# Which tiles of a graph layer are multiplied as plain float32, and which as a split into two parts

### What does this kernel compute?

```python
def _normalize_adj(adj):
    deg = jnp.sum(adj, axis=-1)
    dinv = jnp.power(deg + EPS, -0.5)
    return dinv[:, :, None] * adj * dinv[:, None, :]

def _gcn(x, adj_norm, W, b, act):
    z = jnp.einsum('bij,bjf->bif', adj_norm, x)
    z = jnp.einsum('bif,fo->bio', z, W) + b
    return act(z) if act is not None else z

h = _gcn(x, adj_norm, W1, b1, jax.nn.relu) + x
h = _gcn(h, adj_norm, W2, b2, jax.nn.relu) + h
x = _gcn(h, adj_norm, W3, b3, None) + h
# then, for each graph
h = jnp.einsum('bnd,ed->bne', x, W_w) + W_b
e = jnp.einsum('bjl,bkl->bjk', h @ A, h)
e = e + jnp.swapaxes(e, 1, 2)
attention = jax.nn.softmax(jnp.where(adj > 0, e, NEG), axis=1) * adj
h_prime = jax.nn.relu(jnp.einsum('bij,bjk->bik', attention, h))
coeff = jnp.concatenate([x, h_prime], axis=-1) @ gate_w + gate_b
out = coeff * x + (1.0 - coeff) * h_prime
```

### What was edited?

In the first layer tiles 1, 4, 7 and 10 are plain instead of 1, 4, 7, 9 and 11; in the second layer tile 9 and in the third layer tile 6, the only plain ones there, become split. Everything that follows from the list (which units have their parts made, and which ring buffer each takes) is derived from it.

```diff
-NATIVE = ((1, 4, 7, 9, 11), (9,), (6,))
+NATIVE = ((1, 4, 7, 10), (), ())
 SPLIT_TILES = [(layer, p) for layer in range(L) for p in range(T) if ORDER[layer][p] not in NATIVE[layer]]
 SPLIT_UNIT = [t not in NATIVE[layer] for layer, t, _ in UNITS]
```

### Where does the old version spend its time?

How to read it: one execution, slowest core, us unless ns; L and a number is a source line. 1 busy time by engine, 2 the same in 40 slices (tenths; PEclk the granted TensorE clock), 3 DMA queues, 4 the chain that set the end, 5 groups by cost and what they waited for, 6 DMA issues and landing times.

```text
span 2194.2 us, 26760 instructions
## 1 busy us (share of the span) xinstructions
PE 2121.2 (97%) x8450; PEld 1476.4 (67%) x8450; DVE 1797.9 (82%) x2737; ACT 1643.5 (75%) x2559; POOL 570.6 (26%) x209
## 2 busy tenths in 40 slices
PE   1999999999999999999999999999999999999997
PEld 0477657776577766787667766677656876578754
DVE  5498788888889879897898978988789887889854
ACT  4488775987769877698767977689776897746674
POOL 0001650016400262012710137001460016500263
PEclk9999999999999999999999999999999999999999
DMA  9433585436844377443874438643486335820101
GB/s 274 139 125 125 134 195 150 144 116 157 194 138 159 118 158 194 137 146 101 181 173 150 152 94 193 173 151 128 118 193 177 126 125 136 192 76 1 39 13 45
DMA packets 357723, 303.86 MB, mean 138 GB/s; under 512 B 25680, under 2 KB 316624, under 8 KB 357584
## 3 DMA queue, kind: packets, MB, share of 16 engines
q1 hardware_dynamic: 330288, 269.64, 46.0%
q10 hardware_dynamic: 27296, 32.52, 5.4%
HBM read 276.89 MB, written 25.17 MB: 138 GB/s over the span
## 4 chain that ended last, share of the span: by engine, by line
PE 83%; ACT 9%; DVE 4%; issue 2%; DMA 1%; SPq 1%; ACTq 0%; DVEq 0%
PE ps_z L1136 20%; PE ps_z L1025 10%; PE ps_z L1027 10%; PE ps_z L1029 10%; PE ps_z L1017 7%; PE ps_e L1117 5%; PE ps_e L1119 5%; PE ps_e L1121 5%; ACT a_hi L575 4%; PE ps_e L1041 4%; ACT deg_rows L524 3%; PE ps_z L1285 2%; PE ps_z L1103 1%; PE ps_e L1091 1%; PE ps_z L1092 1%
## 5 line engine op out<-in xcount | busy, mean ns | idle before, releaser
L814 DVE TENSOR_TENSOR a_lo<-adj_t,a_hi 128x1024 fp32r<-128x1024 f32 x574 | 687.0, 1225 | 59.2 <-ACT a_hi L575 57.2
L575 ACT ACTIVATE a_hi<-adj_t 128x1024 fp32r<-128x1024 f32 x542 | 559.0, 1051 | 138.7 <-PE ps_z L1029 132.7
L1172 POOL TENSOR_TENSOR prob<-prob,adj_t 128x2048 f32<-128x2048 f32 (+1 forms) x120 | 460.6, 3839 | 220.9 <-ACT prob L691 220.9
L1136 PE MATMUL ps_z<-prob,h_norm 128*128 128x512 f32 x1024 | 458.0, 592 | 3.7 <-DVE prob L964 3.7
L1025 PE MATMUL ps_z<-a_hi,xs_lo 128*128 128x512 f32 x1268 | 426.8, 418 | 6.0 <-DVE a_lo L814 6.0
L1027 PE MATMUL ps_z<-a_hi,xs_hi 128*128 128x512 f32 x1268 | 392.4, 391 | 0.0
L1029 PE MATMUL ps_z<-a_lo,xs_hi 128*128 128x512 f32 x1268 | 390.9, 389 | 0.0
L1161 POOL TENSOR_TENSOR feat<-feat,bias 128x512 f32<-128x512 f32 x32 | 65.3, 2041 | 1127.2 <-DVE xs_lo L799 1127.2
L1136 PEld LDWEIGHTS ps_z<-prob,h_norm 128*128 128x128 f32 x1024 | 193.0, 189 | 206.7 <-issue 198.2
L745 DVE STREAM_TRANSPOSE adj_t<-stage 128x1024 f32<-128x1024 f32 x224 | 269.3, 1228 | 20.0 <-POOL prob L1172 13.3
L1025 PEld LDWEIGHTS ps_z<-a_hi,xs_lo 128*128 128x128 f32 x1268 | 227.2, 189 | 81.7 <-issue 47.3
(11 more groups left out here) (100 smaller groups left out, 2105.7 us busy)
## 6 DMA issues: line engine op xcount, KB each, us to landing
stage<-in_adj_dram SPq DMA_DIRECT2D x896, 128.0 KB, 3.3
deg_rows<-in_adj_dram SPq DMA_DIRECT2D x194, 512.0 KB, 3.9
deg_rows<-in_adj_dram ACTq DMA_DIRECT2D x30, 512.0 KB, 4.0
first<-in_adj_dram SPq DMA_DIRECT2D x32, 256.0 KB, 14.3
first<-in_adj_dram ACTq DMA_DIRECT2D x32, 256.0 KB, 13.4
x_dram<-feat SPq DMA_DIRECT2D x32, 256.0 KB, 2.4
feat<-in_x_dram SPq DMA_DIRECT2D x60, 128.0 KB, 3.8
h_dram<-h_rows SPq DMA_DIRECT2D x40, 192.0 KB, 2.1
```

The lines of the kernel that those rows point to most:

```text
L575: nc.scalar.activation(a_hi[BUFFER[u]][:], half_columns(t, h), ACT.Copy).then_inc(s_hi_act, 1)
L814: nc.vector.tensor_tensor(a_lo[BUFFER[u]][:], half_columns(t, h), a_hi[BUFFER[u]][:].bitcast(F32), ALU.subtract).then_inc(s_lo, 1)
L1136: last = nc.tensor.matmul(ps_z[g], h_norm[t % 2][:], natural(prob[t % RINGC][:], g), start=t == 0, stop=t == T - 1)
L1172: nc.gpsimd.tensor_tensor(r, r, adj_t[:, t, cols], ALU.mult).then_inc(s_prob, 1)
```

### How long did it take before?

| what | us |
|---|---|
| time, median of 3 runs (2195.84 to 2200.52) | 2196.54 |
| the profiled execution | 2196.04 |
| its span | 2194.2 |
| TensorE (PE) busy in it | 2121.2 (97%) |
| VectorE (DVE) busy | 1797.9 (82%) |
| ScalarE (ACT) busy | 1643.5 (75%) |
| chain that ended last: PE, ACT, DVE | 83%, 9%, 4% |
| `a_hi` by ScalarE, L575, 542 of them, mean of one | 1.051 |
| `a_lo` by VectorE, L814, 574 of them, mean of one | 1.225 |
| PE idle before L1025 for `a_lo`, whole run, 15 times | 6.0 |

### Did it help?

| what | before | after |
|---|---|---|
| time, median of 4 runs, us | 2198.12 | 2217.79 (2216.96 to 2221.82) |
| span of the profiled execution, us | 2194.2 | 2215.8 |
| PE idle before L1025 for `a_lo`, whole run | 6.0 us, 15 times | 22.5 us, 49 times |

A forecast was written before the change was run, and what follows sets the result against it. TensorE was taken as busy almost throughout, with ScalarE lacking idle time in the second and third layer. Six graphs at 2.4 us (14.4), the first's 3.1 and the last's -2.1 gave +15 us: 2211 us, range 2201 to 2219.

The forecast's parts named there:

- TensorE's gain: Each tile turned from plain to split saves 0.71 us of TensorE, 2.72 us a tile in place of 3.43.
- The first layer: First layer of a graph: ScalarE has idle time there, so TensorE's saving counts, -0.7 us.
- The strongest other way: ScalarE's and VectorE's lead suffices, TensorE alone counts: 23 tiles bring 16 us less, 2180 us; faster by over 0.2% had 0.1.
- The third layer: TensorE already waits at 989.01 behind the plain tile, so all 1.9 us of ScalarE's added a_hi shows.
- The second layer: ScalarE has no idle time; its 1.9 us delay exceeds a 0.7 us lead, so the layer grows 1.2 us.
- the smallest lead: Second layer, unit at 943.30: its a_lo is ready 0.7 us ahead of use; delayed 1.9 us, it comes 1.2 late.
- The last graph: Last graph, without row sums: bound by TensorE, so it becomes shorter, -2.1 us.
- The first graph: First graph, two more split tiles and no first layer's saving: 3.1 us longer.

### Why was the prediction right, and which of its terms were off?

**The cause.** The prediction was 2211 us, 15 more than before, with 0.82 on slower. The change makes the kernel slower by 0.93% (2198.12 to 2217.79 us) because in the second and third layer ScalarE has no time for the `a_hi` parts that a split tile needs. Each tile turned from plain to split adds two roundings of about 0.95 us there. In both layers ScalarE has no gap from soon after the layer's start on (27.00 of 27 us in the second layer of the fourth graph). Its busy time in the two layers of that graph rose by 2.0 and 1.9 us (42.55 to 44.54, 44.60 to 46.51), its idle time at their start stayed, and the layers grew by 1.8 to 1.9 us each. With ScalarE's row sums of the next graph cut short, and nothing else changed, the same change was a gain of 5 us (2188.61 to 2183.56), though VectorE still had its further `a_lo` and TensorE its further split units. Done in the two layers alone it cost 26 us (2223.0 against 2197.23), in the first layer alone it gained 4.5 (2192.76).

**TensorE's gain is real, but hidden.** The prediction put a split tile 0.71 us below a plain one and said that this shows only where parts arrive in time. The first layer became 0.6 to 0.7 us shorter a graph (0.3 in one), against the 0.7 forecast. In the last graph, which has no row sums, the second layer too fell from 47.9 to 47.15 us. The strongest other way, 16 us less because TensorE alone counts, shows only with two things taken away: with short row sums and without GpSimd's additions of the third layer's bias the changed kernel took 2170.41 us, 18 us less than the kernel before with short sums alone; the distances between the marks give 16.4 us of it. The kernel before still had the additions, but its third layer was then no longer than its second (47.9 us), so they did not hold it up.

**The third layer.** Forecast +1.9 us, since TensorE already waited for parts behind the plain tile, with ScalarE full. Measured +1.9 (48.7 to 50.6). GpSimd's additions were not the cause: with them left out of the changed kernel the layer stayed at 50.6 us in every graph with row sums. VectorE's own work was not either: with short row sums and no additions the layer took 47.15 us.

**The second layer was under-sized.** Forecast +1.2 us, measured +1.8 to +1.9 in six graphs. The step that failed is the smallest lead, that is the shortest time by which a unit's parts are ready ahead of its matmuls. The prediction took it at the unit that TensorE starts at 943.30 (0.7 us ahead of use) and supposed that VectorE makes each `a_lo` as soon as its `a_hi` is there. VectorE's timeline of the kernel before shows otherwise:

```profile
941.46 1.23 DVE L814 TENSOR_TENSOR a_lo<-adj_t,a_hi 128x1024 fp32r<-128x1024 f32 x1 [0.57 <-ACT a_hi L575]
942.60 0.69 DVE L806 CAST a_hi<-adj_t 128x1024 fp32r<-128x1024 f32 x1
943.20 5.76 DVE L814 TENSOR_TENSOR a_lo<-adj_t,a_hi 128x1024 fp32r<-128x1024 f32 x5
```

The next unit, which TensorE starts at 944.66, has its `a_lo` only from 943.20 on, behind an `a_hi` that VectorE rounds ahead for the unit after it; it ends near 944.4, 0.24 us ahead of use. Where TensorE does wait, it starts 0.15 us after the `a_lo` ends (in this layer an `a_lo` ended at 924.62, and its unit started at 924.77), so only 0.1 us of that lead is to spare. Of ScalarE's delay of 1.9 us, 1.8 then shows, as measured. Six graphs of the 0.65 us that was missing are 4 us.

**The last graph was over-rated.** Forecast -2.1 us, 0.7 in each layer; measured -0.7, -0.75 and +0.9. The prediction called a graph without row sums bound by TensorE. In its third layer VectorE was without a gap (23.00 of 23 us), and GpSimd's bias additions stretched two `xs_lo` of VectorE from 0.34 to 1.39 us. With short sums everywhere this third layer appeared in all eight graphs, at 48.7 to 48.8 us, and fell to 47.15 when the additions were left out. It is worth 1.6 us in the forecast as it stood, and 13 us for whoever relieves ScalarE.

**The sum.** The first graph came out at +2.4 us in its two layers, against +3.1 forecast: its second layer grew by 0.4 only. In that layer TensorE already waited 2.2 us for parts before the change, and short row sums left its length as it was (47.96 and 47.95 us), so the row sums do not set its pace as in the other graphs; what does is open. The under-sized second layer (+4 us), the last graph (+1.5), the first layers' slightly smaller gain (+0.6), the first graph (-0.7) and a load stage that was 0.7 us longer in this execution make up the step from the 15 us forecast to the 21.6 us by which the span grew. The time of 2217.79 us lay in the range of 2201 to 2219, near its top: the two largest misses have the same sign, and that the range held them is partly luck.

**ScalarE's price of a rounding.** One `a_hi` took 1.05 us alone, and two in a row about 2.0 us, 0.95 from start to start. The page "ScalarE: Activation LUTs" of the Trainium skill, section "What ACT_TABLE_LOAD costs", gives 186 ns + 0.833 ns a column for an ACTIVATE with immediate scale and bias, and an overlap of about 93 ns from one to the next. For 1024 columns that is 1.04 us alone and 0.95 us in a row, as an estimate by that page. The trace agrees.

### What carries over to other kernels?

An engine that is 76% busy over the whole span can be the one without a gap in the stage that a change touches: a form of work that saves time on the busiest engine (here 0.71 us of TensorE a tile) has to be paid for in that stage by whoever prepares its operands, and once those parts arrive no earlier than they are used the full price (1.9 us of ScalarE) shows instead of the saving. Compare graphs or layers that differ in one load by the distance between fixed marks (here 47.9 us without ScalarE's row sums, 48.6 with them): that points to the engine that sets the pace before anything is run. When the smallest lead is looked for, read the preparing engine's own order of work, not only its durations.

### What did the runs show of the hardware?

VectorE and GpSimd held each other up. An `xs_lo` (VectorE's small part of the features) of 0.34 us took 1.39 us while GpSimd's addition of the bias ran, and GpSimd's addition took 1.28 us at its shortest, 2.15 us as a rule and 14.10 us where VectorE ran `a_lo` after `a_lo` (2066.42 to 2080.52 in the last graph of the changed kernel, while VectorE was busy without a gap from 2055 to 2078). The page "SBUF — State Buffer" of the Trainium skill, section "SBUF: two separate sides", describes a pair of ports which VectorE, with two inputs in SBUF, and a GpSimd operation that reads SBUF take for a whole instruction, so that the other one blocks. The rows agree with a block. `a_lo` and `xs_lo` each read two tiles from SBUF, and the addition reads SBUF too. An `a_lo` that had started 0.22 us ahead of an addition took its usual 1.21 us (2059.56 to 2060.77), the addition ended 1.16 us behind it, and the slow `xs_lo`, which reads `feat` and `xs_hi`, ended 0.16 us behind the addition.

Float32r and plain float32 matmuls can be set against each other from the rows of the kernel before. Six float32r matmuls of 512 columns take 1.36 us (943.30 to 944.66), 0.23 us each. Four plain float32 ones take 3.43 us, 0.86 us each, so two take 1.72. Both ran at a granted clock of 1.00, that is at 2.4 GHz. Three float32r products are cheaper on TensorE than one plain float32 product, by a fifth.
